# A recurrent kernel: the projection leaves its bank by VectorE, scale and bias row in one instruction

### What is the reference?

```python
# mixer: w = conditioned factors a1, b1, a2, b2 (rank 8 per sequence)
u = einsum('btd,bdr->btr', x, a2)
mid = gelu(einsum('btd,dl->btl', x, base_down) + einsum('btr,blr->btl', u, b2))
v = einsum('blr,btl->btr', b1, mid)
x2 = 2 * x + einsum('btl,kl->btk', mid, base_up) + einsum('bkr,btr->btk', a1, v)
# LSTM: h starts from cond, c from zero
xz = einsum('ntd,dk->ntk', x2, Wx) + b          # the projection, 2048 columns
for t in range(1024):
    ai, af, ao, ag = split(xz[:, t] + h @ Wh, 4)
    c = sigmoid(af) * c + sigmoid(ai) * tanh(ag)
    h = sigmoid(ao) * tanh(c)
out = x2 + hs
```

### What was edited?

VectorE takes the projection bank out with one scalar_tensor_tensor (bank times w_scale plus bias row) at the head of every fourth step, a step after the bank is full; ScalarE's activation and GpSimd's addition for it are gone. The bias rows are scaled once, at the start, into the order in which they are used. The buffer hs has time ahead of channels, so that the 16 words a state store writes are adjacent, and GpSimd's y_sum reads them with a stride. One transpose of x and one of the mixer's evacuations move by a step.

```diff
@@ setup
         xn = take(P, 2, NB, P)
+        bias_n = xn.rearrange("p a b c -> p (a b c)")
...
                 sp.dma_start(w2_sb[0], w2_v[WT - 1]).then_inc(ld_w2[0], 16)
+                sp.wait_ge(br_ok, G)
                 for m in range(2):
                     load_x(sp, m, m)
...
-                nc.gpsimd.tensor_scalar(bias_r[:, 0:3 * D], bias_r[:, 0:3 * D], z_units[:, 0:1], 0.5, ALU.mult,
-                                        ALU.mult).then_inc(br_ok, 1)
-                nc.gpsimd.tensor_scalar(bias_r[:, 3 * D:], bias_r[:, 3 * D:], z_units[:, 0:1], None,
-                                        ALU.mult).then_inc(br_ok, 1)
+                rows = bias_r[:].rearrange("p (q h g r) -> p g (q h) r", q=KC, h=2, g=G)
+                for g in range(G):
+                    nc.gpsimd.tensor_scalar(rows[:, g], bias_n[:, g * D:(g + 1) * D].rearrange("p (a r) -> p a r", a=2 * KC),
+                                            z_units[:, 0:1], 0.5 if g < 3 else 1.0, ALU.mult, ALU.mult).then_inc(br_ok, 1)
...
-                act.dma_start(bias_r[:], b.partition_broadcast(P)).then_inc(ld_br, 16)
+                act.dma_start(bias_n, b.partition_broadcast(P)).then_inc(ld_br, 16)
...
-        hs = take(P, KC, NB, 2 * TB)
+        hs = take(P, 2 * TB, KC, NB)
...
-        TURN_X_AT = (4, 9, 13, 17)
+        TURN_X_AT = (5, 9, 13, 17)
...
+        X2_AT = [s + (s % KC == 0) for s in OUT_AT]
@@ queue of SyncE
-                    sp.wait_ge(biased, u + 1)
+                    sp.wait_ge(ev_ok, u + 1)
...
-                            sp.wait_ge(biased, n * (2 * KC) + (k + 5))
+                            sp.wait_ge(ev_ok, n * (2 * KC) + (k + 5))
@@ GpSimd
-                        hs[:, :, 2 * i:2 * i + 2, bass.ds(((n + 1) & 1) * TB, TB)].rearrange("p c b t -> p b c t"),
+                        hs[:, bass.ds(((n + 1) & 1) * TB, TB), :, 2 * i:2 * i + 2].rearrange("p t c b -> p b c t"),
...
-                def add_bias(u, buf, q):
-
-                    pool.wait_ge(ev_ok, u + 1)
-                    pool.sem_inc(pace["pool"], 1)
-                    rows = xz_ev[buf].rearrange("p (h g r) -> p h g r", h=2, g=G)
-                    nc.gpsimd.tensor_tensor(rows, rows, bias_r[:].rearrange("p (g q h r) -> p q h g r", g=G, q=KC, h=2)[:, q],
-                                            ALU.add).then_inc(biased, 1)
...
-                        if s % KC == 0:
-                            add_bias(n * (2 * KC) + (KC + s // KC), s // KC & 1, s // KC % KC)
@@ ScalarE
-                def take_projection(u, buf, sent):
-
-                    act.wait_ge(proj_ps, u + 1)
-                    if sent is not None:
-                        act.wait_ge(ld_seed[buf], 16 * KC * sent)
-                    nc.scalar.activation(xz_ev[buf], proj_bank[buf][:], ACT.Identity, scale=proj_s).then_inc(ev_ok, 1)
...
-                            if s % KC == KC - 1:
-                                take_projection(n * (2 * KC) + ahead, ahead & 1, n * KC + ahead // 2)
@@ VectorE
-                        if s == OUT_AT[B]:
+                        if s == X2_AT[B]:
...
+                def take_projection(u, buf, q, sent):
+
+                    dve.wait_ge(proj_ps, u + 1)
+                    if sent is not None:
+                        dve.wait_ge(ld_seed[buf], 16 * KC * sent)
+                    nc.vector.scalar_tensor_tensor(
+                        out=xz_ev[buf], in0=proj_bank[buf][:], scalar=w_scale[:, 0:1],
+                        in1=bias_r[:, D * q:D * (q + 1)], op0=ALU.mult, op1=ALU.add).then_inc(ev_ok, 1)
...
-                    nc.vector.tensor_tensor(hs[:, ch, :, pos], os_[half][:], tc[half][:],
+                    nc.vector.tensor_tensor(hs[:, pos, ch, :], os_[half][:], tc[half][:],
...
-                    nc.vector.tensor_tensor(h_st[:, turn, ch, NB * low:NB * (low + 1)], hs[:, ch, :, pos],
+                    nc.vector.tensor_tensor(h_st[:, turn, ch, NB * low:NB * (low + 1)], hs[:, pos, ch, :],
...
+                dve.wait_ge(br_ok, G)
+                for u in range(KC):
+                    take_projection(u, u & 1, u, u // 2 if u > 1 else None)
...
                             if s in TURN_X_AT:
                                 turn_x(n + 3, TURN_X_AT.index(s), 1 - blk, r + (2 + blk))
+                            if s % KC == 0:
+                                ahead = KC + s // KC
+                                take_projection(n * (2 * KC) + ahead, ahead & 1, ahead % KC, n * KC + ahead // 2)
                             mix(n + 2, blk, s)
```

More of the change, by code:

```diff
@@ L527, in lowrank_mixer_then_lstm @@
         ld_seed = pair("ld_seed")
-        biased = sem("biased")
         ev_ok = sem("ev_ok")
@@ L555, in lowrank_mixer_then_lstm @@
         out_v = out.rearrange("b (m t) (q j) -> m q t b j", t=TB, q=KC)
-        x2s_t = x2s.rearrange("p c (b t) -> p (c b) t", t=TB)
-        hs_t = hs.rearrange("p c b t -> p (c b) t")
         def mix_out(i):
@@ L651, in y_scale @@
                     nc.gpsimd.tensor_scalar(y_t, y_t, 1.0 / H_SCALE, None, ALU.mult).then_inc(y_scaled, 1)
-                def add_bias(u, buf, q):
-                    pool.wait_ge(ev_ok, u + 1)
-                    pool.sem_inc(pace["pool"], 1)
-                    rows = xz_ev[buf].rearrange("p (h g r) -> p h g r", h=2, g=G)
-                    nc.gpsimd.tensor_tensor(rows, rows, bias_r[:].rearrange("p (g q h r) -> p q h g r", g=G, q=KC, h=2)[:, q],
-                                            ALU.add).then_inc(biased, 1)
-                for u in range(KC):
-                    add_bias(u, u & 1, u)
                 pool.wait_ge(state_ok, 5)
@@ L820, in _ @@
                 gate_s = act.alloc_register("gate_s")
-                proj_s = act.alloc_register("proj_s")
                 act.reg_load(gate_s, gate_scale[0:1, 0:1].bitcast(U32))
-                act.reg_load(proj_s, w_scale[0:1, 0:1].bitcast(U32))
                 def mix(m, s):
@@ L868, in _ @@
                     mix(0, s)
-                for u in range(KC + 1):
-                    take_projection(u, u & 1, u // 2 if u > 1 else None)
                 act.wait_ge(z_init, 1)
@@ L882, in _ @@
                             t = n * TB + s
-                            ahead = KC + 1 + s // KC
                             mix(n + 2, s)
-                            if s % KC == KC - 1:
-                                take_projection(n * (2 * KC) + ahead, ahead & 1, n * KC + ahead // 2)
                             gates(0, t)
```

### What did one profiled run look like?

How to read it: one execution, slowest core, us unless ns; L and a number is a source line. 1 busy time by engine, 2 the same in 40 slices (tenths; PEclk the granted TensorE clock), 3 DMA queues, 4 the chain that set the end, 5 groups by cost and what they waited for, 6 DMA issues and landing times.

```text
span 4137.0 us, 184273 instructions
## 1 busy us (share of the span) xinstructions
PE 3877.5 (94%) x74808; PEld 2746.3 (66%) x74808; DVE 2932.9 (71%) x14934; ACT 1888.7 (46%) x8598; POOL 562.0 (14%) x541
## 2 busy tenths in 40 slices
PE   4799999999999999999999999999999999999998
PEld 1476666666666666666666666666666666666665
DVE  3267777777777777777777777777777777777776
ACT  0044444444444444444444444444444444444444
POOL 0011111111111111111111111111111111111111
PEclk7999999999999999999999999999999999999999
DMA  9511111111111111111011111111111111111111
GB/s 291 188 25 31 28 28 26 28 31 30 29 29 31 26 27 29 31 28 31 24 30 29 31 30 27 31 26 28 31 28 30 30 29 26 27 31 31 28 31 26
DMA packets 141991, 162.51 MB, mean 39 GB/s; under 512 B 26296, under 2 KB 96952, under 8 KB 140000
## 3 DMA queue, kind: packets, MB, share of 16 engines
q1 hardware_dynamic: 137808, 145.37, 13.5%
q0 software_dynamic: 608, 4.26, 0.4%
q10 hardware_dynamic: 2736, 1.12, 0.1%
HBM read 65.13 MB, written 17.30 MB: 20 GB/s over the span
## 4 chain that ended last, share of the span: by engine, by line
PE 74%; DVE 13%; ACT 7%; issue 2%; POOL 0%; ACTq 0%; DMA 0%; SPq 0%; POOLq 0%; DVEq 0%
PE bank L773 43%; PE bank L762 18%; DVE z L940 5%; PE bank L734 5%; PE bank L703 5%; DVE zt L934 4%; ACT bank L840 3%; ACT gt L854 3%; DVE arena L968 1%; DVE parts L946 1%; DVE h_st L976 1%; PE bank L708 1%; PE bank L739 1%; ACT os L859 1%; DVE gt L953 1%
## 5 line engine op out<-in xcount | busy, mean ns | idle before, releaser
L773 PE MATMUL bank<-wh_hi,h_st 128*32 128x256 f16 x32768 | 1866.2, 274 | 157.3 <-DVE h_st L976 128.4
L773 PE MATMUL bank<-wh_lo,h_st 128*32 128x256 f16 x32768 | 1856.2, 273 | 4.1 <-issue 4.1
L854 ACT ACTIVATE gt<-z 128x64 f32<-128x64 f32 x2048 | 511.4, 250 | 2029.1 <-DVE z L940 2029.1
L934 DVE STREAM_TRANSPOSE zt<-bank 128x256 f32<-128x256 f32 x2048 | 917.9, 448 | 568.4 <-PE bank L773 562.0
L762 PE MATMUL bank<-wx_m,arena 128*128 128x512 f32 x2088 | 1169.8, 644 | 0.7 <-DVE arena L926 0.7
L773 PEld LDWEIGHTS bank<-wh_hi,h_st 128*32 128x32 f16 x32768 | 870.7, 96 | 445.6 <-DVE h_st L976 346.4
L840 ACT ACTIVATE bank<-arena,turn_mask 128x256 f32<-128x256 f32 x2050 | 942.9, 460 | 2.7 <-DVE arena L999 2.7
L773 PEld LDWEIGHTS bank<-wh_lo,h_st 128*32 128x32 f16 x32768 | 879.1, 97 | 13.2
L940 DVE TENSOR_TENSOR z<-zt 128x64 f32<-128x64 f32 x2048 | 583.3, 285 | 35.2
L658 POOL TENSOR_TENSOR arena<-arena,bias_r 128x512 f32<-128x512 f32 x260 | 330.9, 1273 | 1860.1 <-ACT arena L836 1860.1
L946 DVE SCALAR_TENSOR_TENSOR parts<-gt 128x32 f32<-128x32 f32 x2048 | 393.5, 192 | 243.6 <-ACT gt L854 243.6
(11 more groups left out here) (104 smaller groups left out, 1433.3 us busy)
## 6 DMA issues: line engine op xcount, KB each, us to landing
arena<-arena SPq DMA_DIRECT2D x1040, 64.0 KB, 2.0
arena<-in_L_cond_W_dram SPq DMA_DIRECT2D x16, 2048.0 KB, 17.8
arena<-in_x_dram SPq DMA_DIRECT2D x144, 128.0 KB, 3.2
out_dram<-arena SPq DMA_DIRECT2D x264, 64.0 KB, 1.7
arena<-in_L_cond_Wh_dram SPq DMA_DIRECT2D x4, 1024.0 KB, 23.1
arena<-in_L_cond_Wx_dram POOLq DMA_DIRECT2D x4, 1024.0 KB, 21.5
bias_r<-in_L_cond_b_dram ACTq DMA_DIRECT2D x1, 1024.0 KB, 5.3
arena<-in_L_cond_W_dram SPq DMA_DIRECT2D x1, 1024.0 KB, 8.8
```

The costliest lines, as they stand in the source:

```text
L773: mm = nc.tensor.matmul(z_bank[n_half][32 * q:32 * q + 4 * NB, 0:256], h_st[:, parity, kb, :], wh_v[part][:, kb, :, q, 64 * n_half:64 * n_ ...
L854: nc.scalar.activation(gt[half][:, 0:8, :], z[half][:], ACT.Tanh, scale=gate_s).then_inc(gt_ok[half], 1)
L934: nc.vector.transpose(zt[half][:].rearrange("p a b -> p (a b)"), z_bank[half][:, 0:256]).then_inc(zt_ok[half], 1)
```

### What were the times without the change?

| | before |
|---|---|
| median of 3 runs | 4142.78 us (4140.92 to 4146.46) |
| profiled execution | 4141.09 us, its span 4137.0 us |
| TensorE matmul busy | 3877.5 us (94%) |
| VectorE busy | 2932.9 us (71%) |
| ScalarE busy | 1888.7 us (46%) |
| GpSimd busy | 562.0 us (14%) |
| granted TensorE clock, mean | 0.992 of full speed |

### Did it help?

| | before | after |
|---|---|---|
| median | 4142.77 us | 4017.81 us (4015.22 to 4021.82) |
| profiled execution's span | 4137.0 us | 4019.0 us |

The account below looks back on a forecast made before the run. TensorE was taken to bound the loop, 3877.5 of 4137.0 us busy. 4142.8 less 128 for the stall plus 18 for the overrun is about 4033, given as 4030 us, range 4005 to 4085.

Parts of the forecast that it names:

- The stall and its price, 128 us: GpSimd's bias addition holds up VectorE's sum of the gate parts; TensorE then waits, about 160 stalls of 0.8 us.
- ScalarE's evacuation is off the path: ScalarE's evacuation of the projection bank, which the change takes away, was said to be off the path.
- The new VectorE instruction fits into 0.83 us of room, or overruns by 0.07, 18 us in all: One 512-element VectorE instruction in every fourth step, 256 in all, before the first transpose; 0.83 us before VectorE is held up.
- the two prices given, 0.67 and 0.90: New instruction's time in us: 0.67 at about 1 ns an element, 0.90 from the three-operand form's 0.64 plus 0.26.
- Nothing counted for the denser buffer: The denser output buffer may shorten two stores a little; nothing was counted for it.
- The way to slower: New instruction overruns by 0.45 us, 115 in all; GpSimd's output sum stalls the gate sum, 51: 4181 us; slower 0.05.

### Why was the prediction right?

The main cause is that GpSimd's addition of the bias row, 1.27 us in every fourth step, held up VectorE's sum of the gate parts, on the path that TensorE waits for. With that addition alone left out of the kernel before, the time fell from 4142.3 us (its median beside the experiments) to 4015.84; with an addition of the same size put back into the changed kernel, for nobody's use, it rose from 4017.81 to 4122.14.

- *The stall and its price, 128 us.* Read from one wait of 0.80 us and from the 128.4 us of waits released by the state's store; the addition left out gave 126 us. The prediction divided one by the other and got 160 stalls of 0.8 us. In the trace 160 sums took over 0.6 us, but that the count agrees is luck, for there are three kinds. The 128 additions that queued behind GpSimd's scaling of the output made the sum 0.78 us longer each, 100 us in all. In one step of each block, 32 in all, the addition began late because ScalarE had another bank to take out first; there the sum was 0.48 us longer on average, 15 us. The other 95 that met an addition lost 0.11 us each, 11 us. Issuing the scaling two steps later turned the first kind into the third and gave 87 us with every instruction kept; the second kind stayed. The prediction also put nearly all of TensorE's idle time before the high-half matmuls. That holds inside the loop; of the whole span's 259.5 us of idle time it is 157.3, and most of the rest stands outside the loop.
- *ScalarE's evacuation is off the path.* Right: with it kept and only the addition left out the time was 4015.84 us, no longer than the changed kernel's, and the trace lists no wait of TensorE for the state any more.
- *The new VectorE instruction fits into 0.83 us of room, or overruns by 0.07, 18 us in all.* It took 0.75 us, between the two prices given, 0.67 and 0.90, and it fits: with the old output buffer and no addition, the 240 steps away from the loop's turn that hold it take 3.678 us on average, as they do in the kernel before without the addition. (ScalarE's relief was not run apart; but the transpose behind the new instruction starts 0.93 us after the last subtraction starts, as in a step without it.) The 18 us counted for the overrun came near the truth by luck. Between those two kernels, 4027.36 and 4015.84 us, lie 11.5 us, and they stand elsewhere: one step in each block, without the new instruction, is 0.29 us longer, 32 times, with VectorE idle for 0.21 us, and the step across the loop's turn, which holds it, is 0.33 us longer, 16 times, after VectorE stood idle for 0.76 us. The profile names nothing that VectorE waits for there, so the cause is open.
- *Nothing counted for the denser buffer.* Here the sum left out 9.5 us: with the buffer alone put back the time was 4027.36 against 4017.81. The state's full-precision store went from 184 to 172 ns and the subtraction behind it from 180 to 175; both lie between a step's tanh and the next step's matmuls.
- *The way to slower.* The prediction feared a new instruction of 1.28 us, and GpSimd's output sum growing until it stalls the gate sum by 0.4 us in every eighth step. The second exists, smaller and rarer. GpSimd's output sum did grow, from 860 to 1116 ns, and in one step of each block it reaches into VectorE's sum; with the old buffer no sum took more than 0.23 us. The changed kernel's timeline shows the two, and the sum takes 0.37 us:

```profile
2006.19 1.10 POOL L641 TENSOR_TENSOR arena<-arena 128x256 f32 x1 [25.42 <-DVE arena L951]
```

```profile
2007.02 0.37 DVE L923 TENSOR_TENSOR z<-zt 128x64 f32<-128x64 f32 x1
```

All such excess of that sum is 4.6 us in the span. The new instruction at twice 0.64 us did not come.

So the terms are 126 gained by the addition's absence, 11.5 paid for taking the bank out by VectorE, 9.5 had back from the buffer: 4142.3 to 4018, against a forecast of 4030 that had 128, 18 and nothing. The measured terms are differences from one run to the next, so they add up in any case. The mechanism forecast is the one that the runs show, the largest term was sized to 2 us, and the two small ones are off by 6.5 and 9.5 us, both to the slow side.

The stalled instruction was one with two inputs in SBUF, two slices of the transposed gate parts. In the kernel before, the transpose that reads a PSUM bank and begins at 2004.74 us took its usual 0.45 us although GpSimd's addition began at 2004.88, while the sum, begun at 2005.22, ended 0.08 us after the addition's end at 2006.15. In the Trainium skill, "SBUF — State Buffer", section "Who interferes with whom", a VectorE instruction with two SBUF inputs contends with a GpSimd instruction that reads SBUF, and the later one blocks until the first ends. The traces agree: in the kernel before, each of the 255 sums that began during an addition ended 0.08 us after it, 1.01 us long in the window shown, and the sum took 0.22 us where none ran.

### What carries over to other kernels?

When one instruction's longest duration is several times its median, look at what the other engines ran just then: here 217/224/1015 ns gave away a stall that no wait of VectorE showed, since it counted as busy time. Here a GpSimd addition on SBUF beside a VectorE sum with two SBUF inputs cost nearly what was left of it when the sum began (0.79 us with 0.93 left, 0.13 with 0.26 left), so first try to start such work earlier (87 us by moving one instruction), then to take it away. Work moved onto a busy engine is cheap if it fits a wait that is there in any case: 0.75 us in a gap of that size left the step at 3.678 us. Look at the other steps as well, for here most of the cost stood in steps without the new work.

### What did the runs show of the hardware?

- A read of adjacent words replaced by a stride cost GpSimd's 256-element sum 256 ns (860 to 1116), while storing 16 adjacent words in place of 16 spread ones gave VectorE only 12 ns (184 to 172).
- VectorE's three-operand instruction took 0.75 us for 512 elements out of a bank with adjacent output, and 0.64 for 256 with a strided output and another order of reading: the price per element of one form does not carry to another.
